# A 1024-wide residual sum moved from GpSimd to VectorE in a token, time-mix and quantised FFN layer

### What is the reference?

```
h = emb(x) * 16                                # rows of w0 gathered, times w1
n = layernorm(h)
n = n + time_mix(layer_norm(n, g1, b1))        # k, v, r projections, WKV scan, wo
n = n + channel_mix(layer_norm(n, g2, b2))     # cwk, relu squared, cwv, gate cwr
h = h + n
h = h + fp4_ffn(layernorm(h))                  # x and weights blockwise quantised, gate, up, silu, down
```

### What was edited?

The sum goes from GpSimd's list to VectorE's, between `b_x1` of a chunk and `c_sn1` of the chunk before it. Its waits (stores of the chunk that used the buffer two chunks back, and in chunk 1 the turned weights) go with it. GpSimd keeps the gathers and the small coefficient operations.

```diff
     "dve": [...
-        ("c_rn0", 1), ("c_stat1", 1), ("w_split0", 0), ("c_down1", 2), ("c_split0", 1), ("b_x1", 0), ("c_sn1", 1),
-        ("c_up0", 1), ("w_quant1", 0), ("c_rn1", 1), ...
+        ("c_rn0", 1), ("c_stat1", 1), ("w_split0", 0), ("c_down1", 2), ("c_split0", 1), ("b_x1", 0), ("b_sum", 0),
+        ("c_sn1", 1), ("c_up0", 1), ("w_quant1", 0), ("c_rn1", 1), ...
-    "pool": [("gather1", -1), ("c_coef0", 1), ("c_coef1", 1), ("b_sum", 0), ("b_coef", 0), ("a_coef", -1),
-        ("gather0", -2)],
+    "pool": [("gather1", -1), ("c_coef0", 1), ("c_coef1", 1), ("b_coef", 0), ("a_coef", -1), ("gather0", -2)],
...
-            def sum_b(ch):
-                B.wait_emptied(pool, ch, "o1")
-                for j in range(2):
-                    at(pool, stored[j], ch.back(2), 16)
-                if ch.base == 1:
-                    pool.wait_ge(s_wt, 5)
-                nc.gpsimd.tensor_tensor(h1[:, ch.parity], h0[:], x1[:], ALU.add).then_inc(b_sum.sem, 1)
...
+            def sum_b(ch):
+                B.wait_emptied(dve, ch, "o1")
+                for j in range(2):
+                    at(dve, stored[j], ch.back(2), 16)
+                if ch.base == 1:
+                    dve.wait_ge(s_wt, 5)
+                nc.vector.tensor_tensor(h1[:, ch.parity], h0[:], x1[:], ALU.add).then_inc(b_sum.sem, 1)
```

More of the change, by code:

```diff
@@ L497, in coef_c @@
                 return step
-            walk("pool", {"gather0": gather(0), "gather1": gather(1), "a_coef": coef_a, "b_sum": sum_b, "b_coef": coef_b, "c_coef0": coef_c(0), "c_coef1": coef_c(1)})
+            walk("pool", {"gather0": gather(0), "gather1": gather(1), "a_coef": coef_a, "b_coef": coef_b, "c_coef0": coef_c(0), "c_coef1": coef_c(1)})
         @block.tensor
@@ L1311, in _ @@
             walk("dve", {"a_stat": emb, "a_mix": mix_a, **{f"a_wkv{k}": lambda ch, k=k: wkv_a(ch, k) for k in range(1, 5)},
-                              "b_x1": out_b, "b_mix": mix_b, "b_low": low_b, "w_key": key_w, **each(value, "b_value", 2), **each(statistics_c, "c_stat", 2), **each(scale_c, "c_sn", 2), **each(round_c, "c_rn", 2),
+                              "b_x1": out_b, "b_sum": sum_b, "b_mix": mix_b, "b_low": low_b, "w_key": key_w, **each(value, "b_value", 2), **each(statistics_c, "c_stat", 2), **each(scale_c, "c_sn", 2), **each(round_c, "c_rn", 2),
                               **each(up, "c_up", TILES), **each(scale_up, "c_sq", TILES), **each(round_up, "c_rq", TILES), **each(down, "c_down", 2), **each(quant_w, "w_quant", 3),
```

### What did one profiled run look like?

One profiled execution on the slowest core, in us unless ns is written; L12 is line 12 of the kernel. 1 busy time (PEld: TensorE's weight loads), 2 busy tenths in 40 slices (PEclk: granted clock), 3 DMA queues, 4 the chain that ended last, 5 costly groups with the idle time before them and its releaser, 6 DMA issues.

```text
span 736.5 us, 11025 instructions
## 1 busy us (share of the span) xinstructions
PE 699.5 (95%) x3852; PEld 591.2 (80%) x3852; DVE 622.4 (85%) x1099; ACT 509.1 (69%) x863; POOL 143.2 (19%) x220
## 2 busy tenths in 40 slices
PE   5989889999999999999999999999999999899977
PEld 4949757888788978897788868897888879798867
DVE  0578887989898989989898989989898989994796
ACT  2564799488947885688947986698847985673231
POOL 2304220421023302321032302321042101300100
PEclk9999999999999999999999999999999999999999
DMA  4800000101010001000010101001010000000000
GB/s 130 262 29 29 0 29 2 28 1 30 1 43 16 24 6 43 15 1 30 16 44 1 29 1 44 16 0 29 15 45 1 0 1 16 15 1 16 14 1 29
DMA packets 13395, 19.41 MB, mean 26 GB/s; under 512 B 999, under 2 KB 10781, under 8 KB 13341
## 3 DMA queue, kind: packets, MB, share of 16 engines
q1 hardware_dynamic: 10736, 10.31, 4.3%
q0 software_dynamic: 2560, 8.39, 3.9%
q10 hardware_dynamic: 44, 0.01, 0.0%
HBM read 14.51 MB, written 4.19 MB: 25 GB/s over the span
## 4 chain that ended last, share of the span: by engine, by line
PE 57%; DVE 21%; ACT 9%; issue 7%; POOL 4%; DMA 1%; DVEq 0%; ACTq 0%; POOLq 0%
PE psC L652 11%; PE psB L606 11%; PE psB L577 11%; PE psA L568 9%; PE psC L680 5%; PE psA L538 3%; PE psC L667 2%; PE psA L526 2%; ACT takev L766 2%; DVE normc L1209 1%; DVE normc L1206 1%; DVE normc L1212 1%; DVE mix L1131 1%; POOL rows L449 1%; DMA rows<-L_tok_w,ids_now 1%
## 5 line engine op out<-in xcount | busy, mean ns | idle before, releaser
L577 PE MATMUL psB<-cwv_s,kkT 128*128 128x256 f32 x512 | 113.2, 379 | 0.7 <-ACT kkT L868 0.7
L577 PEld LDWEIGHTS psB<-cwv_s,kkT 128*128 128x128 f32 x512 | 96.5, 190 | 16.8 <-issue 2.9
L568 PE MATMUL psA<-mix,kvr_s 128*128 128x512 f32 x192 | 88.1, 603 | 5.6 <-DVE mix L1011 3.2
L652 PE MATMUL psC<-up_hi,xq_hi 128*128 128x352 f32 x256 | 84.2, 329 | 4.6 <-DVE hqT_lo L1282 2.4
L652 PE MATMUL psC<-up_hi,xq_lo 128*128 128x352 f32 x256 | 82.6, 322 | 0.0
L652 PE MATMUL psC<-up_lo,xq_hi 128*128 128x352 f32 x256 | 82.5, 322 | 0.0
L449 POOL DMA_INDIRECT rows<-L_tok_w,ids_now x32 | 37.7, 1177 | 230.1 <-PE psA L526 218.5
L1011 DVE SCALAR_TENSOR_TENSOR mix<-hT,rest,mix 128x512 f32<-128x512 f32 x80 | 54.4, 746 | 21.2 <-ACT mix L782 21.2
L568 PEld LDWEIGHTS psA<-mix,kvr_s 128*128 128x128 f32 x192 | 36.1, 193 | 43.6 <-issue 39.1
L538 PE MATMUL psA<-w_s,rowsT 128*128 128x256 f32 x256 | 58.9, 384 | 0.0
L606 PE MATMUL psB<-key_hi,cwk_hi 128*128 128x512 f32 x128 | 57.4, 449 | 0.0
(11 more groups left out here) (182 smaller groups left out, 1683.4 us busy)
## 6 DMA issues: line engine op xcount, KB each, us to landing
out<-h SPq DMA_DIRECT2D x16, 256.0 KB, 2.1
mix<-L_attn_cwk SPq DMA_DIRECT2D x1, 1024.0 KB, 8.6
cwv_s<-L_attn_cwv SPq DMA_DIRECT2D x1, 1024.0 KB, 11.4
hq<-L_ffn_w_gate SPq DMA_DIRECT2D x1, 704.0 KB, 4.9
hq<-L_ffn_w_up SPq DMA_DIRECT2D x1, 704.0 KB, 6.9
w_s<-L_tok_w SPq DMA_DIRECT2D x1, 512.0 KB, 3.6
rows<-L_tok_w,ids_now POOLq DMA_INDIRECT x32, 4.0
h<-L_ffn_w_down SPq DMA_DIRECT2D x1, 352.0 KB, 7.4
```

The source lines that it names most:

```text
L568: mm = nc.tensor.matmul(psA[:, A.slot(f"{name}{d}")], kvr_s[:, w, k, d * P:(d + 1) * P], mix[:, w, k].rearrange("p c t -> p (c t)"), start ...
L577: mm = nc.tensor.matmul(psB[:, B.slot(name), q * D:(q + 1) * D], lhsT(k, 2 * j + q), weight[:, k, :], start=(k == 0), stop=(k == nk - 1))
L652: mm = nc.tensor.matmul(psC[:, C.slot(name), f, 0:INTER // 2], a[:, k, t * P:(t + 1) * P], b[:, w, k, f * (INTER // 2):(f + 1) * (INTER // ...
```

### What were the times without the change?

| what | value |
|---|---|
| median of 3 runs | 738.41 us (736.99 to 740.07) |
| profiled execution, its time | 738.6 us |
| profiled execution, its span | 736.5 us |
| TensorE busy | 699.5 us, 95% |
| VectorE busy | 622.4 us, 85% |
| ScalarE busy | 509.1 us, 69% |
| GpSimd busy | 143.2 us, 19% |
| chain that ended last | PE 57%, DVE 21%, ACT 9%, issue 7%, POOL 4% |
| mean granted TensorE clock | 0.995 |

### What was expected?

The prediction took TensorE, waiting on VectorE's chain between chunks, as the bound: 1.2 us less 0.3 us is 0.9 us, times 7 chunks 6.3 us on 738.4 us, ramp even. It forecast 744.7 us, between 739.5 and 747.5 us.

### Faster or slower?

The edit cost 0.54% of the run time.

The changed kernel takes 743.65 us (median of 13 executions, 740.62 to 744.09) against 738.41 us (13 executions, 736.91 to 740.2). The ratio is 1.0054 with a 95% interval of 1.0043 to 1.0066: slower by 4.0 us (3.2 to 4.9 us). The medians lie 5.2 us apart, as the changed kernel's executions come in two groups (740.62 to 742.57 us at a mean granted clock of 0.998, 743.65 to 744.09 us at 0.993 or 0.995) and its median is the lowest of the upper one; the ratio is the better measure. The profiled execution took 742.1 us (span 740.0 us).

What follows compares the result with a forecast made beforehand.

Steps and rivals of the forecast that it cites:

- TensorE waits for VectorE at the boundary, in spite of its 95% busy share: Between two chunks, TensorE's line 636 transposes start 0.14 us after VectorE's last rounding, so work added ahead of line 1191 delays everything.
- 1.2 us for 1024 elements, 0.3 us back from the small operation behind it, 0.9 us net, 6.3 us in 7 chunks: VectorE's chain between chunks: sum adds 1.2 us, line 1193 returns 0.3 us, net 0.9 us in 7 of 8 chunks.
- The ramp is even: First chunk: no net change, as earlier coefficients and later weight quantisation offset each other.
- GpSimd's earlier coefficients buy little: Coefficients begin about 1.1 us earlier, but ScalarE's normalisation waits behind a square, and column transposes stand behind line 636.
- The strongest way to the other side: Earlier coefficients end ScalarE's wait for GpSimd, returning 1.1 us in each of 8 chunks: about 737 us; no separate chance given.
- The store had landed by the time VectorE asked: Before VectorE's moved sum: the store it waits for should have landed by then; no size given.
- The 733 us: Time given within the strongest way to the other side, if the sum on VectorE falls wholly into slack.

### Why was the prediction right, and which term it left out?

**The main cause of the slowdown** is that the sum stands on VectorE in the chain that TensorE waits for. There it takes 1.14 us a chunk; with the sum narrowed to 4 of 256 columns in six of the eight chunks and all else kept, the step from the residual to TensorE's transposes fell from 9.14 to 8.13 us and the profiled span from 740.0 to 734.0 us. On GpSimd the same sum took 2.41 us but cost the kernel only 0.5 to 0.6 us a chunk: narrowing it there in the same six chunks brought 738.8 us down to 734.9 us. The way, the range and the mechanism of the forecast came out. Its size did not quite: 6.3 us were forecast, and 3.2 to 4.9 us are the measured interval. That the median of the changed kernel (743.65 us) lies nearer to the forecast 744.7 us than the ratio does is chance, as its executions lie in two groups and the median fell on the edge of the upper one.

**TensorE waits for VectorE at the boundary, in spite of its 95% busy share: right.** The last rounding releases TensorE 0.14 us later in both profiles, and the wait grew from 0.56 to 1.44 us at one boundary, from 6.6 to 12.9 us in all.

**1.2 us for 1024 elements, 0.3 us back from the small operation behind it, 0.9 us net, 6.3 us in 7 chunks: right in sum.** The sum takes 1.23 us (1.14 us up to the next operation's start), the small operation 0.19 us instead of 0.49 us, the step 0.86 us more, and the seven steps 6.25 us more. At the first of the seven GpSimd's sum began earlier in the kernel before, and the small operation took 0.18 us there already; nothing came back, and that step grew by 1.23 us. The other six grew by 0.76 to 0.89 us, a little less than forecast, which made up for it.

**The ramp is even: right within the clock's noise**, -0.4 us by a run with the ramp of before at the changed kernel's clock.

**GpSimd's earlier coefficients buy little: right, but a wait beside them was left out, and this is the missing term.** The prediction saw that ScalarE's normalisation then waits for the square, and it does: counted from the residual it ended only 0.06 us earlier (8.78 instead of 8.84 us). What stood in no term of the sum is that in the kernel before TensorE's column transposes waited for this normalisation, which ended at 394.25 us while TensorE's transposes of line 636 ended at 394.32 us. The column transposes began 0.66 us after the start of line 636 and took 1.07 us in the chain. In the changed kernel VectorE releases TensorE 0.86 us later, the normalisation has ended by then, and the column transposes begin 0.47 us after the start of that line and take 0.87 us in the chain. This hidden wait is worth 0.2 us a chunk, 1.5 us in all. It needs no earlier coefficients: with GpSimd's sum kept and an extra one of the same width on VectorE, the coefficients ended later than in the kernel before (7.2 instead of 6.7 us after the residual), and the column transposes still began 0.46 us after the start of line 636:

```profile
403.53 0.63 PE L636 MATMUL psC<-ident,normc 128*128 128x128 f32 x4 [2.43 <-DVE normc L1215]
403.99 1.42 PE L548 MATMUL psB<-ident,mix 128*128 128x128 f32 x8
```

Another 0.5 us came back at two boundaries where in the kernel before small gaps stood on VectorE ahead of the residual (0.2 us at 302.76 us, 0.4 us at 547.15 us). The same two gaps stood there with GpSimd's sum narrowed, so its length did not make them; what did is not shown. 6.25 - 1.5 - 0.5 - 0.4 = 3.85 us in place of 6.3 us, and 4.0 us were measured.

**The strongest way to the other side**, 1.1 us back in each chunk, was wrong by its size. Counted from the residual, the coefficients began 1.0 us earlier (3.24 instead of 4.21 us) but ended only 0.5 us earlier (6.21 instead of 6.74 us), since GpSimd's first small operation took 1.08 us instead of 0.24 us while VectorE summed, and its third 1.04 us instead of 1.45 us. And a normalisation that is early gains nothing behind a TensorE that is late. The 733 us given there for a sum wholly in slack does not come out of its own figures either: 8 x 1.1 us off 738.4 us would be 729.6 us.

**The store had landed by the time VectorE asked: right.** No idle time stands before the sum in any of its 8 places.

A rule of the Trainium skill, SBUF — State Buffer, section "Who interferes with whom", says that VectorE and GpSimd share a pair of ports that one of them locks for a whole instruction. By it a VectorE instruction with two SBUF inputs blocks against a GpSimd instruction that reads SBUF, and one in a two-port mode against GpSimd at all. The runs agree: an extra 1024-wide sum on VectorE took 2.26 us beside GpSimd's sum and 1.19 us with that one narrowed, and GpSimd's first small operation took 1.08 us beside VectorE's sum and 0.24 us without it. The small `tensor_scalar` of line 1193 took 0.49 us against 0.19 us and ended as GpSimd's sum did, which fits a two-port mode; no run here shows its mode. By the same section a reduction does not contend on this chip, and the reduction of line 1191 takes 0.69 us both beside GpSimd's sum and without it.

### What carries over to other kernels?

Price an operation by the place it stands in, not by its length: 2.4 us on an engine with slack cost 0.5 to 0.6 us here, and 1.2 us on the engine that the bottleneck waits for cost 1.0 us. To know what an operation costs where it is, keep its waits and cut its width; two such runs, one for each place, give the outcome of a move as the difference of two prices. Where TensorE waits for two engines that finish within 0.1 us of each other, pushing one of them back hides the wait for the other, so the delay costs less than its length. No run placed the sum elsewhere in VectorE's list, so it is not shown that VectorE has no cheaper place for it.

### What was not expected of the hardware?

- With GpSimd's 2.42 us sum kept and a second 128x1024 f32 sum added on VectorE, that one took 2.24 us (median) beside GpSimd's, and 1.19 us where GpSimd's was narrowed; it ended 1.08 us after GpSimd's, nearly its whole length. The two wide sums hardly overlapped: together they took 3.5 us (395.11 to 398.61 us), 2.42 us and 1.08 us.
- With both of these sums in the kernel, waits of TensorE of 2.4 to 2.7 us were followed by a lower granted clock at three of six boundaries (0.66 over 5 us at 319, 404 and 571 us) and by 1.00 at the other three, while the clock stayed at 1.00 behind every wait of 1.4 to 1.7 us at these boundaries in the changed kernel's profile. The longest of those waits, 2.71 us, had no fall behind it, so their length alone doesn't tell. Where the clock fell, a step 1.0 us longer than the changed kernel's cost 2.6 us, the rest being 1.6 us longer as well.
